# A graph layer on one core: index stage reordered, later tiles of dst turned in a later turn, first statistics ahead of the gathered dst

**Profile.** How to read it: one execution, slowest core, us unless ns; L and a number is a source line. 1 busy time by engine, 2 the same in 40 slices (tenths; PEclk the granted TensorE clock), 3 DMA queues, 4 the chain that set the end, 5 groups by cost and what they waited for, 6 DMA issues and landing times.

```text
span 534.2 us, 15272 instructions
## 1 busy us (share of the span) xinstructions
PE 503.1 (94%) x3185; PEld 417.3 (78%) x3185; DVE 499.6 (94%) x2013; ACT 489.6 (92%) x1675; POOL 360.6 (67%) x408
## 2 busy tenths in 40 slices
PE   3599999999999999999999999999999999999980
PEld 2478888888888888888888877888888888888860
DVE  5889999999999999999999999999999999999952
ACT  2279999999999999999999999999999999999980
POOL 5537767767767767767767757677677677677541
PEclk9999999999999999999999999999999999999995
DMA  4456656655655655655655655566566556556211
GB/s 128 114 144 188 196 180 190 200 181 170 196 185 169 197 184 168 196 183 171 197 183 170 198 166 176 170 183 194 173 183 194 172 183 193 183 182 198 90 60 37
DMA packets 102113, 91.15 MB, mean 171 GB/s; under 512 B 13160, under 2 KB 89445, under 8 KB 102084
## 3 DMA queue, kind: packets, MB, share of 16 engines
q0 software_dynamic: 15760, 51.43, 29.4%
q1 hardware_dynamic: 86324, 39.41, 26.4%
HBM read 65.19 MB, written 25.60 MB: 170 GB/s over the span
## 4 chain that ended last, share of the span: by engine, by line
PE 84%; DVE 9%; ACT 2%; issue 2%; POOL 1%; DVEq 0%; ACTq 0%; POOLq 0%
PE agg_ps L1005 22%; PE h_ps L1028 15%; PE y_ps L1038 14%; PE h_ps L1018 9%; PE h_ps L1019 8%; PE h_ps L1020 8%; PE x_ps L991 7%; DVE result L842 2%; DVE x_hat L798 1%; DVE stats L765 1%; DVE one_hot L823 1%; DVE x_lo L808 1%; ACT squares L588 1%; DVE mean_var L774 0%; ACT x_hat L537 0%
## 5 line engine op out<-in xcount | busy, mean ns | idle before, releaser
L470 POOL TENSOR_TENSOR x_keep<-x_in,beta_all 128x512 f32<-128x512 f32 x98 | 124.7, 1273 | 61.0 <-DVE neg_mean L789 58.2
L1005 PE MATMUL agg_ps<-one_hot,edges 128*128 128x88 f32 (+1 forms) x1176 | 144.7, 273 | 0.0
L1005 PEld LDWEIGHTS agg_ps<-one_hot,edges 128*128 128x128 f32 x1176 | 140.3, 193 | 0.2 <-DVE one_hot L823 0.2
L1038 PEld LDWEIGHTS y_ps<-w3c,h 128*128 128x128 f32 x784 | 102.8, 191 | 48.2 <-issue 45.9
L300 POOL TENSOR_TENSOR result<-result,x_keep 128x512 f32<-128x512 f32 x97 | 123.2, 1270 | 10.4 <-DVE result L842 7.7
L842 DVE SCALAR_TENSOR_TENSOR result<-y_ps,rstd,gamma_all 128x128 f32<-128x128 f32 x392 | 110.4, 345 | 2.2
L1038 PE MATMUL y_ps<-w3c,h 128*128 128x128 f32 x784 | 103.4, 275 | 1.4 <-ACT y_ps L580 1.4
L1028 PE MATMUL h_ps<-h,w2s 128*128 128x512 f32 x196 | 104.2, 613 | 0.1
L588 ACT ACTIVATE squares<-y_ps 128x128 f32<-128x128 f32 x392 | 102.8, 286 | 0.0
L305 POOL DMA_DIRECT2D out_dram<-result x97 | 54.6, 562 | 59.9 <-POOL result L300 56.1
L588 ACT ACTIVATION_READ_ACCUMULATOR squares<-y_ps 128x1 f32 x392 | 86.0, 219 | 0.0
(11 more groups left out here) (108 smaller groups left out, 744.6 us busy)
## 6 DMA issues: line engine op xcount, KB each, us to landing
edges<-in_edge_attr_dram SPq DMA_DIRECT2D x588, 64.0 KB, 2.0
x_in<-in_x_dram POOLq DMA_DIRECT2D x98, 256.0 KB, 3.7
out_dram<-result POOLq DMA_DIRECT2D x97, 256.0 KB, 2.6
dst_i<-in_dst_dram SPq DMA_DIRECT2D x1, 195.3 KB
out_dram<-result SPq DMA_DIRECT2D x1, 168.0 KB
w<-in_L_gnn_W_dram SPq DMA_DIRECT2D x2, 64.0 KB, 2.4
dst_win<-in_dst_dram,row_i POOLq DMA_INDIRECT x5, 2.5
w2s<-in_L_gnn_W_dram SPq DMA_DIRECT2D x1, 64.0 KB, 2.5
```

The lines of the kernel that those rows point to most:

```text
L470: pool.tensor_tensor(kept(t), x_in[:, t.ring(X_BUFS), :].rearrange("p (r f) -> p r f", r=ROWS), beta_all[:, :].unsqueeze(1).to_broadcast([ ...
L1005: last = pe.matmul(sums[:, :, q:q + n], edges[:, t.ring(EDGE_BUFS), w, :], hots[:, w, :, 0:n], start=True, stop=True)
L1038: last = pe.matmul(y[:, r * P:(r + 1) * P], h2[:, t.ring(PAIR), r * P:(r + 1) * P], w3c[:, :], start=False, stop=(r == ROWS - 1), skip_gro ...
```

**Old kernel.**

- median of 3 runs: 535.24 us (535.11 to 535.67)
- profiled execution: 535.8 us, span 534.2 us
- PE (TensorE) busy: 503.1 us, 94%
- DVE (VectorE) busy: 499.6 us, 94%
- ACT (ScalarE) busy: 489.6 us, 92%
- chain that ended last: PE 84%, DVE 9%, ACT 2%
- mean granted TensorE clock: 0.989

**Reference program.**

```python
def layer(x, dst, edge_attr, W1, b1, W2, b2, W3, b3, gamma, beta):
    h = jnp.maximum(layernorm(x), 0.0)                     # eps 1e-5
    agg = jax.ops.segment_sum(edge_attr, dst, num_segments=50000)
    h = jnp.concatenate([h, agg], axis=-1)                 # 256 wide
    h = jax.nn.relu(h @ W1 + b1)
    h = jax.nn.relu(h @ W2 + b2)
    h = h @ W3 + b3
    return x + layernorm(h) * gamma + beta
```

**Patch.** In the index stage the columns of bounds are copied by ScalarE and not by VectorE; the rows and starts of the first two tiles come ahead of the test for falling dst; the test for windows that hold too many edges is made on columns (`faults`, one column a tile, and one for the falls) and summed by one product. In the turns, the statistics of group 1 come behind `normalise(0)`, the subtraction of bounds of tile 0 behind the statistics of group 0, `w1_lo` behind the first one-hot, the later tiles' subtraction, turns and copy one turn later; the filler is 12 products in one place and not 6 in two; `y_ps` is claimed one buffer at a time. `act` issues ScalarE's work, `dve` VectorE's, `pe` TensorE's. Declarations of tiles and semaphores are left out of the diff.

```diff
@@ -323,11 +323,11 @@
 
         IX_CLEAR = 1
         IX_PICK = (5, 7)
-        IX_PAST = (8, 10)
-        IX_FALLS = 11
-        IX_ROWS = (13, 22)
-        IX_STARTS = (15, 20)
-        IX_DONE = 18
+        IX_PAST = (8, 13)
+        IX_ROWS = (10, 17)
+        IX_STARTS = (12, 23)
+        IX_FAULTS = 18
+        IX_DONE = 20
         PREPARED = 2
         PARTS = (slice(0, EARLY), slice(EARLY, BOUNDS))
         TILE_PARTS = (range(0, EARLY_TILES), range(EARLY_TILES, TILES))
@@ -509,6 +509,10 @@
 
             act.wait_ge(s_ix, IX_CLEAR)
             act.activation(act_scratch[:, :], eps_col[:, :], ACT.Sqrt)
+            act.wait_ge(s_boundps, 1)
+            for k in range(TILES):
+                last = act.activation(bound_col[0:TILE_ROWS[k], k:k + 1], agg_ps[1][0:TILE_ROWS[k], k:k + 1], ACT.Copy)
+            last.then_inc(s_bound, 1)
             act.wait_ge(s_weights, 16 * WEIGHT_LOADS)
             act.activation(w1_hi[:, :, :], w1[:, :, :], ACT.Copy).then_inc(s_split, 1)
             act.activation(mean_scratch[:, 0, :], w3s[:, :], ACT.Copy, scale=-1.0 / D,
@@ -574,7 +578,7 @@
 
                 if not there(t):
                     return
-                act.wait_ge(s_owned, 1)
+                act.wait_ge(s_owned, 1 if is_first(t) else 2)
 
                 wait_count(act, s_scaled, t.g - t.depth(PAIR) + 1)
                 act.activation(y_ps[t.ring(PAIR)][:, :].rearrange("p (r f) -> p r f", r=ROWS),
@@ -636,15 +640,12 @@
             dve.memset(ones_col[:, :], 1.0)
             dve.memset(ones_bf_col[:, :], 1.0)
             dve.memset(run_blocks_col[:, :], float(RUN_BLOCKS))
-            dve.memset(falls_any[:, :], 0.0)
+            dve.memset(faults[:, :], 0.0)
             dve.memset(eps_col[:, :], EPS)
             dve.memset(next_f[:, :], float(N))
             dve.memset(zeros[:, :], 0.0)
             step(dve.memset(zeros_bf[:, :], 0.0))
             assert steps[0] == IX_CLEAR
-            dve.wait_ge(s_boundps, 1)
-            for k in range(TILES):
-                dve.tensor_copy(bound_col[0:TILE_ROWS[k], k:k + 1], agg_ps[1][0:TILE_ROWS[k], k:k + 1])
             dve.wait_ge(s_dst, 16)
             dve.wait_ge(s_next, 16)
             dve.tensor_copy(next_f[0:DST_PARTS - 1, :], next_i[0:DST_PARTS - 1, :])
@@ -697,44 +698,44 @@
                                          ALU.min, ALU.mult)
 
             pass_blocks(0)
-            dve.tensor_tensor(falls[:, RUN - 1:RUN], dst_f[:, RUN - 1:RUN], next_f[:, :], ALU.is_gt)
-            step(dve.tensor_tensor(falls[:, 0:RUN - 1], dst_f[:, 0:RUN - 1], dst_f[:, 1:RUN], ALU.is_gt))
-            pass_blocks(1)
-            step(dve.tensor_reduce(falls_any[0:DST_PARTS, :], falls[:, :], AX_X, ALU.max))
-            assert steps[0] == IX_FALLS
-
             dve.wait_ge(s_rank, 1)
             find_rows(0, agg_ps[0])
             dve.wait_ge(s_rank, 2)
-            early, late = h1_ps[0:1, 0:EARLY], h2_ps[0:1, 0:LATE]
-            find_first_blocks(0, early)
+            find_first_blocks(0, h1_ps[0:1, 0:EARLY])
             step(find_starts(slice(0, EARLY), slice(0, EARLY)))
             assert steps[0] == IX_STARTS[0]
+            pass_blocks(1)
+            dve.tensor_tensor(falls[:, RUN - 1:RUN], dst_f[:, RUN - 1:RUN], next_f[:, :], ALU.is_gt)
+            step(dve.tensor_tensor(falls[:, 0:RUN - 1], dst_f[:, 0:RUN - 1], dst_f[:, 1:RUN], ALU.is_gt))
+            step(dve.tensor_reduce(faults[0:DST_PARTS, TILES:TILES + 1], falls[:, :], AX_X, ALU.max))
 
             dve.wait_ge(s_rank, 3)
-            find_first_blocks(1, late)
+            find_rows(1, y_ps[1])
             ends = -(SPAN + RUN_BLOCKS + 0.5)
-            dve.scalar_tensor_tensor(out=too_far[:, 0:EARLY - 1], in0=early[:, 1:EARLY], scalar=ends,
-                                     in1=start_f[:, 0:EARLY - 1], op0=ALU.add, op1=ALU.is_gt)
-            step(dve.scalar_tensor_tensor(out=too_far[:, EARLY - 1:WINDOWS], in0=late, scalar=ends,
-                                          in1=start_f[:, EARLY - 1:WINDOWS], op0=ALU.add, op1=ALU.is_gt))
-            dve.tensor_reduce(far_any[:, :], too_far[:, :], AX_X, ALU.max).then_inc(s_falls, 1)
-            dve.wait_ge(s_falls, 2)
-            step(dve.tensor_tensor(bad_i[:, :], agg_ps[1][0:1, 0:1], far_any[:, :], ALU.add))
+            dve.scalar_tensor_tensor(out=faults[:, 0:TILES - 1], in0=y_ps[1][:, TILES:2 * TILES - 1], scalar=ends,
+                                     in1=row_f[:, 0:TILES - 1], op0=ALU.add, op1=ALU.is_gt)
+            n = TILE_ROWS[TILES - 1]
+            step(dve.scalar_tensor_tensor(out=faults[0:n, TILES - 1:TILES], in0=y_ps[1][0:n, 2 * TILES - 1:2 * TILES],
+                                          scalar=ends, in1=row_f[0:n, TILES - 1:TILES], op0=ALU.add, op1=ALU.is_gt))
+            assert steps[0] == IX_FAULTS
+            dve.wait_ge(s_rank, 4)
+            dve.wait_ge(s_faults, 1)
+            step(dve.tensor_reduce(faults_any[:, :], agg_ps[1][0:1, 0:TILES + 1], AX_X, ALU.max))
+            step(dve.tensor_copy(bad_i[:, :], faults_any[:, :]))
             assert steps[0] == IX_DONE
 
+            find_first_blocks(1, h2_ps[0:1, 0:LATE])
             step(find_starts(slice(EARLY, FULL_BOUNDS), slice(EARLY, FULL_BOUNDS)))
             step(find_starts(slice(FULL_BOUNDS, GROUPS * WINS), slice(LAST_FIRST, WINDOWS)))
             assert steps[0] == IX_STARTS[1]
-            dve.wait_ge(s_rank, 4)
-            find_rows(1, y_ps[1])
-
-
-            dve.wait_ge(s_weights, 16 * WEIGHT_LOADS)
-            dve.wait_ge(s_split, 1)
-            dve.tensor_tensor(w1_lo[:, :, :], w1[:, :, :], w1_hi[:, :, :].bitcast(F32), ALU.subtract) \
-                .then_inc(s_split, 1)
             dve.wait_ge(s_consts, 1)
+            dve.wait_ge(s_bound, 1)
+
+            def split_w1():
+                dve.wait_ge(s_weights, 16 * WEIGHT_LOADS)
+                dve.wait_ge(s_split, 1)
+                dve.tensor_tensor(w1_lo[:, :, :], w1[:, :, :], w1_hi[:, :, :].bitcast(F32), ALU.subtract) \
+                    .then_inc(s_split, 1)
 
             def subtract_bounds(k):
 
@@ -845,12 +846,16 @@
                 last.then_inc(s_scaled, 1)
 
             def fast():
-                subtract_bounds(0)
-
                 def turn(at):
-                    x_stats(at(3))
+                    if is_first(at(-1)):
+                        copy_located()
+                    if not is_first(at(2)):
+                        x_stats(at(3))
                     reciprocal_x(at(2))
-                    x_mean_var(at(3))
+                    if not is_first(at(2)):
+                        x_mean_var(at(3))
+                    if is_first(at(3)):
+                        subtract_bounds(0)
                     reciprocal_y(at(-2))
                     negative_mean(at(2))
                     scale_y(at(-2))
@@ -858,24 +863,27 @@
                     low_agg(at(1))
                     normalise(at(2))
                     if is_first(at(2)):
+                        x_stats(at(3))
+                        x_mean_var(at(3))
                         copy_first_located()
                     make_one_hot(at(2))
                     if is_first(at(2)):
+                        split_w1()
+                    if is_first(at(1)):
                         for k in range(1, TILES):
                             subtract_bounds(k)
-                    if is_first(at(1)):
-                        copy_located()
                     if is_last(at(-2)):
                         dve.wait_ge(s_out, LAST)
                         add_kept(dve, at(-2))
                 all_turns(dve, turn)
 
             def general():
+                split_w1()
                 dve.tensor_copy(gen_rel[:, :], dst_f[:, :]).then_inc(s_grel, 1)
 
                 def turn(t):
                     x_stats(t)
-                    dve.memset(far_any[:, :], 0.0)
+                    dve.memset(faults_any[:, :], 0.0)
                     x_mean_var(t)
                     reciprocal_x(t)
                     negative_mean(t)
@@ -926,16 +934,15 @@
                 pe.matmul(pick, block_hi[:, :], run_pick[:, cols], start=True, stop=False)
                 pe.matmul(pick, block_lo[:, :], run_pick[:, cols], start=False, stop=True).then_inc(s_pick, 1)
 
-            def rank_rows(counts, part):
-
-                for k in TILE_PARTS[part]:
-                    n, cols = TILE_ROWS[k], slice(k * P, k * P + TILE_ROWS[k])
-                    at = k - TILE_PARTS[part].start
+            def rank_rows(counts, tiles, ahead):
+
+                for at, k in enumerate(tiles):
+                    n, cols = TILE_ROWS[k], slice(k * P + ahead, k * P + ahead + TILE_ROWS[k])
                     pe.matmul(counts[0:n, at:at + 1], past_first[:, cols], run_blocks_col[0:DST_PARTS, :],
                               start=True, stop=False)
                     last = pe.matmul(counts[0:n, at:at + 1], past_block[:, cols], ones_bf_col[0:RUN_BLOCKS, :],
                                      start=False, stop=True)
```

(45 more changed lines are left out.)

**Estimate beforehand.** The opening was taken to bound the kernel, through the start of TensorE's first layer-1 product. Layer 1 about 2.4 us earlier, less about 0.8 given back by VectorE, made a 1.6 us gain: 533.6 us, range 532.3 to 535.2.

**After the run.** Change in run time: -0.36%.

The changed kernel takes 533.25 us (median) against 535.17 us, a ratio of 0.9964 with a 95% interval of 0.9952 to 0.9977: 1.9 us shorter. Measured again beside the last runs, on a second chip, the ratio was 0.9968 (0.9958 to 0.9979). The profiled execution took 533.05 us. One of the six executions of the changed kernel was in a slow state (726.61 us at a mean granted clock of 0.661, against 0.988 to 0.989 in the other five), and all ratios are of fast runs alone.

The account below looks back on a forecast made before the run.

Parts of the forecast that it names:

- What bounds the opening: Opening: TensorE hardly pauses once layer 1 starts (27.26 us), so that start and what the next turns give back set the time.
- VectorE enters the turns 1.8 us sooner: Index stage: with bounds copied by ScalarE and work reordered, VectorE enters the fast path 1.8 us earlier than 17.18 us.
- 0.9 us of it are left when x is turned: Order of statistics: ScalarE's x_hat(0) rows wait for VectorE, 3.5 us against 2.35, leaving some 0.9 of 1.8 us.
- TensorE gains from the filler: Before layer 1: doubled filler keeps TensorE busy until x is turned, so sums may take nearer 1.30 us than 2.48.
- VectorE's agg_lo (what rounding leaves of the edge sums) is then the limit: Before layer 1: without dst turns and second filler, agg_lo(0) limits; it had ended at 26.18 us, 1.1 us before layer 1.
- 0.8 us are given back by VectorE: Next turns: VectorE, without 1.1 us of slack and with four subtractions still to do, gives back about 0.8 us.
- The other side: the clock falls in the gap that the filler held: Removed filler's gap: first layer-1 products and sums at half speed, with ScalarE's wait 536.2 us; chance of slower 0.07.

**Why the prediction was right, and which of its terms were mis-sized.**

The forecast was a gain of 1.6 us; measured were 1.9. The main cause is that TensorE comes sooner to the first product of layer 1 (24.69 us and not 27.26, counted along the chain of waits), and 2.39 us of that last to the fourth group, behind which the two traces differ by 0.3 us. Twelve filler products (their results nobody reads) keep TensorE busy right up to group 0's transposes of x and edge sums, which then take 1.93 us and not 3.57; and no filler and no turns of dst are left between them and layer 1. The number that shows it: with six fillers and all else of the change the kernel took 536.60 us, 0.29% over the kernel before instead of 0.36% under it. So the gain needs the filler. The 3.5 us between the two are not the filler's share of the 1.9, since with six fillers layer 1 and the next transposes were slow as well, and VectorE entered the turns 0.65 us later in that trace.

- *What bounds the opening.* The prediction held that the time follows the start of layer 1 of group 0, less what the next turns give back. Right: in ten profiled executions, with T3 (the start of group 3's transposes) from 36.11 to 43.48 us, the way from T3 to the last transposes took between 471.73 and 472.13 us.
- *VectorE enters the turns 1.8 us sooner.* The mechanism was right, the term too large: it was 1.20 us (17.18 to 15.98). dst landed so that VectorE began at 5.23 us and not at 4.9, and the new stage has waits of 0.58 us for the products that count the rows and 0.38 us for the one that sums the faults.
- *0.9 us of it are left when x is turned.* 0.29 us were. ScalarE's rows of x_hat (the normalised x) did wait for the statistics of group 1, as foreseen: from mean_var of group 0 (17.28) to their end (20.81) it was 3.53 us, with 3.5 forecast. The error is the one of the step before, carried on.
- *TensorE gains from the filler.* Right, and too cautious: the prediction let the sums fall from 2.48 towards 1.30 us, which they did, but the transposes ahead of them sped up as well (the modelled 1.09 us of the four became 0.63). So layer 1 came 2.57 us sooner where 2.4 was forecast, although VectorE was later than thought: two misses nearly cancel, and that is luck.
- *VectorE's agg_lo (what rounding leaves of the edge sums) is then the limit.* Right: layer 1 waited for it until 24.54 us, 1.65 us behind the end of the sums. Before, agg_lo waited 0.96 us for ScalarE's copy of the sums; now that copy was ready at 23.53 us, and agg_lo began at 23.87, straight behind VectorE's own work.
- *0.8 us are given back by VectorE.* This term was wrong in kind as well as in size. Nothing was given back in the turn of the four subtractions: the gain is 2.62 us at the transposes of group 1 and 2.60 at those of group 2. In that turn the subtractions took the place of the copies of the later tiles (0.62 and 0.15 us) and of 0.78 us of waiting for ScalarE. The 0.2 us came back one turn later and on TensorE: from the transposes of group 2 to those of group 3 it is 4.92 us in the three profiled kernels with the old turns and 5.13 to 5.15 in the seven with the new ones, which claim their second output buffer there.
- *The other side: the clock falls in the gap that the filler held.* It didn't: after a wait of 1.80 us, 1.58 of them idle in the trace of the second chip, the first product of layer 1 took 0.47 us and the next ones came every 0.23. With six fillers the same products came every 0.43, but there the sums ahead of the gap had been slow already.

The parts don't add up. In the kernel before, the filler in one place gave 0.6 us alone, the new index stage 0.6 us alone, and the new turns with their filler nothing; the whole gave 1.9 (1.7 on a second chip). One reason was tested: with the new turns alone, VectorE's two rows of x_hat of group 1 took 2.08 us while GpSimd added x_keep (x + beta, kept for the output) of group 2; with this one addition put off they took 0.59 us, and the kernel went from as long as before to 0.6 us shorter, 0.9 us by two ratios whose intervals just touch. With the filler alone the same two rows took 2.04 us, and with the index stage alone four subtractions took 3.02 us and not 0.86. That the whole change gains more because it suffers less of this is argued, not shown: its gathers are issued sooner, so that GpSimd's additions start at 20.56 us and not at 22.63, but neg_mean (an input of ScalarE's rows) took 1.20 us and not 0.13 and x_hat of group 1 took 1.07, together 1.55 us too long, against 2.16 with the new turns alone. How the 1.9 us divide stays open, as does why the change with its last gathers issued later lost about 1 us: x_hat wasn't held in its trace.

The prediction took the 2.48 us for TensorE's lower level. The profile's granted clock reads 1.00 for 21 to 25 us in both kernels, yet the same twelve products took 2.48 and 1.30 us, a ratio of 1.9, close to that of the two levels, 2.4 and 1.2 GHz; durations told the level here and the granted clock didn't. The Trainium skill says in "TensorE: Matmul & The Clock Gate", section "What's actually happening", that "the default state is throttled, and activity releases the throttle"; the runs agree, with modelled sums of 2.69 us behind six fillers and a hole of 1.32 us, and of 1.46 us behind twelve fillers and no hole.

**What to carry to other kernels.**

Where an opening ends in a first burst of TensorE work, keep TensorE busy without a hole right up to that burst, and take away filler that stands between its products and the next engine's input; six products fewer and a hole of 1.3 us ahead of the burst cost 3.5 us here, though one execution in twelve escaped most of it. Measure a bundle of small moves together and apart: a part that gains nothing alone can be held up by an operation of an engine off the critical path, as the new turns were. When VectorE has an operation that takes twice its usual time, look at what GpSimd runs at that moment.

**What the runs showed that was not expected.**

VectorE operations stood still until a GpSimd operation ended. x_hat, 0.60 us by itself, took 2.04, 2.08 and 3.62 us; in the changed kernel it was neg_mean that took 1.20 us and not 0.13, ending at 23.35 with x_keep's 23.33, and on the second chip w1_lo, 1.49 us and not 0.42. With the new index stage alone four subtractions of bounds took 3.02 us and not 0.86. Operations that read a PSUM buffer (x_lo and agg_lo, 0.68 us) and the batch statistics (0.86 us) kept their times beside x_keep. The Trainium skill, "SBUF — State Buffer", section "Who interferes with whom", says that VectorE's second port pair is GpSimd's too, as an exclusive lock: a VectorE instruction with two SBUF inputs contends with a GpSimd instruction that reads SBUF, and copies, casts and tensor_scalar can contend in their 2-port modes; the one that comes second is blocked. The traces agree: neg_mean and w1_lo have two SBUF inputs, x_hat and the subtractions are tensor_scalar, and x_keep reads SBUF.

The same standstill makes the index stage uneven. In the first profile of the change past_first took 0.35 us; where dst was ready at 5.54 us and not at 5.23, past_first (a tensor_scalar too) met GpSimd's last constant, and VectorE entered the turns at 16.62 us and not at 15.98. VectorE's, then GpSimd's timeline of the change with its last gathers issued later:

```profile
6.61 0.75 DVE L662 TENSOR_SCALAR past_first<-bound_row,first_f 125x256 bf16<-125x256 f32 x1
```

```profile
6.64 0.58 POOL L427 IOTA group_node<- 125x512 f32 x1
```

So 0.31 us in the landing of a transfer became 0.64 us.

The moment at which TensorE got fast moved as well. In six profiles twelve fillers, begun at 17.76 to 18.87 us, led into the transposes without a hole: in the changed kernel, on both chips, and in the new turns alone the transposes behind them took 0.61 to 0.63 us, in the other three 1.05 or 1.06, and in one of these the sums were slow in part too (1.94 us by the modelled ends, against 1.46).
